# Stream half of a two-branch transformer kernel: k's projection, the squares, the rotated q and the row maximum in another order

### Which function is being tuned?

```python
def attn_layer(x, Wqkv, qs, ksc, Wo):
    qkv = x @ Wqkv                      # 128 -> 3 * 1024
    q, k, v = split(qkv)                # 16 heads of 64
    q = l2norm(q) * qs ; k = l2norm(k) * ksc
    q = q * cos * scale + rotate_half(q) * sin * scale
    k = k * cos * inv + rotate_half(k) * sin * inv
    # each window of 32 tokens sees itself and the window before
    sim = einsum(q, k) * 8.0 ; sim = where(mask, -max, sim)
    return softmax(sim) @ v @ Wo

def ffn_layer(x, g, bln, W1, b1, W2, b2):
    a, gate = split(layernorm(x) * g + bln) @ W1 + b1)
    return a * gelu(gate) @ W2 + b2

for i in range(6):
    x = attn_layer(shift_tokens(x), ...) + x
    x = ffn_layer(shift_tokens(x), ...) + x
```

### Which lines change?

- TensorE: k's projection of tile n + 3 is issued by banks. Bank 2's goes between the turning of q and the turning of k; bank 3's goes, in even halves, between the turning of k and v's projection, and in odd halves stays behind v's projection.
- ACT: in even halves the squares of k go from the head of the half to behind the copies of the turned context. The exponentials run over the even heads 0, 2, 4, 6 first, then 1, 3, 5, 7, then 8 to 15, and the first four wait only for the first bank's row maximum.
- DVE: the row maximum and its scaling are done by bank, two reductions and two scalings in place of one each. In odd halves the sum of the rotated q goes behind the MLP's centring. The normalised k goes ahead of the diagonal and of the row sums.

```diff
--- before.py
+++ after.py
@@ -1016,7 +1016,7 @@
             return steady(PLACE, 10 * TILES, what, l, t) + i + 1 + CREDIT
 
         H2 = BD // 2
-        N_STEPS, S_STEPS = 3 + 13 + 1, 3
+        N_STEPS, S_STEPS = 3 + 13 + 1, 4
 
         def within(l, t):
 
@@ -1431,11 +1431,16 @@
                                 pe.sem_inc(M["passed"], 1)
                         if exists(u, d + 1):
                             turn_q(u, d + 1)
+                        if exists(u, d + 3):
+                            project(u, d + 3, 1, (0,))
+                        if exists(u, d + 1):
                             turn_k(u, d + 1)
+                        if d == 0 and exists(u, d + 3):
+                            project(u, d + 3, 1, (1,))
                         if exists(u, d + 2):
                             project_v(u, d + 2)
-                        if exists(u, d + 3):
-                            project(u, d + 3, 1)
+                        if d == 1 and exists(u, d + 3):
+                            project(u, d + 3, 1, (1,))
                         if d == 1 and two is not None:
                             pe.wait_ge(s_xn, two + 1)
                             pe.sem_inc(M["passed"], 1)
@@ -1499,9 +1504,12 @@
                         out_of_ring(i, dst(slice(4 * i, 4 * i + 4)))
 
                 def exps(u, d):
-                    act.wait_ge(s_sub, tile(u, d) + 1)
+                    act.wait_ge(s_sub, 2 * tile(u, d) + 1)
                     act.sem_inc(M["passed"], 1)
-                    for h in range(BH):
+                    for i, h in enumerate((0, 2, 4, 6, 1, 3, 5, 7, *range(BH // 2, BH))):
+                        if i == 4:
+                            act.wait_ge(s_sub, 2 * tile(u, d) + 2)
+                            act.sem_inc(M["passed"], 1)
                         at = BANK * (6 + h % 2) + 2 * WIN * (h // 2)
                         ins = nc.scalar.activation(pe_[:, h, :], ps[:, at:at + 2 * WIN], ACT.Exp, bias=less[:, h:h + 1],
                                                    scale=rq[:, d % 2, h:h + 1])
@@ -1548,7 +1556,7 @@
                 def pair(u):
                     one, two = (behind(u, k) for k in (1, 2))
                     for d in range(PAIR):
-                        if exists(u, d + 2):
+                        if d == 1 and exists(u, d + 2):
                             squares(u, d + 2, 1)
                         if exists(u, d + 3):
                             stage(u, d + 3)
@@ -1556,6 +1564,8 @@
                             nc.scalar.activation(warm[:], M["eps"][:], ACT.Exp)
                         if exists(u, d - 1):
                             turned_out(CT_, u, d - 1, lambda c: ct[:, c, :])
+                        if d == 0 and exists(u, d + 2):
+                            squares(u, d + 2, 1)
                         if exists(u, d):
                             exps(u, d)
                             turned_out(PT_, u, d, lambda c: pt[:, c, :])
@@ -1656,20 +1666,21 @@
                 def row_max(u, d):
                     n = tile(u, d)
                     st = Steps(dve, s_2, S_STEPS * n)
-                    by_bank = lambda v: v.rearrange("p (c r) -> p r c", r=2)
+                    of_bank = lambda v, r: v.rearrange("p (c r) -> p r c", r=2)[:, r, :]
                     dve.wait_ge(s_s, 2 + n + 1)
                     dve.wait_ge(s_e, 2 * n + 2)
-                    st.did(V.tensor_reduce(by_bank(mxb[:]),
-                                           ps[:, BANK * 6:BANK * 8].rearrange("p (r c e) -> p r c e", r=2, e=2 * WIN),
-                                           AX.X, ALU.max))
-                    st.wait()
-                    V.scalar_tensor_tensor(out=less[:], in0=mxb[:], scalar=-1.0, in1=rq[:, d % 2, :],
-                                           op0=ALU.mult, op1=ALU.mult).then_inc(s_sub, 1)
+                    for r in range(2):
+                        st.did(V.tensor_reduce(of_bank(mxb[:], r),
+                                               ps[:, BANK * (6 + r):BANK * (7 + r)].rearrange("p (c e) -> p c e", e=2 * WIN),
+                                               AX.X, ALU.max))
+                        st.wait()
+                        V.scalar_tensor_tensor(out=of_bank(less[:], r), in0=of_bank(mxb[:], r), scalar=-1.0,
+                                               in1=of_bank(rq[:, d % 2, :], r), op0=ALU.mult, op1=ALU.mult).then_inc(s_sub, 1)
 
                 def row_sums(u, d):
                     n = tile(u, d)
                     st = Steps(dve, s_2, S_STEPS * n)
-                    st.n = 1
+                    st.n = 2
                     dve.wait_ge(s_e, 2 * n + 4)
                     st.did(V.tensor_reduce(sumb[:], pe_[:], AX.X, ALU.add))
                     st.wait()
@@ -1756,8 +1767,9 @@
                             hidden(three, 2)
                         if exists(u, d):
                             row_max(u, d)
+                        if ahead and even:
+                            rotated_q_sum(u, d + 2)
                         if ahead:
-                            rotated_q_sum(u, d + 2)
                             squares_summed(u, d + 2)
                         if even and three is not None:
                             dve.wait_ge(s_o, three + 1)
@@ -1774,6 +1786,8 @@
                             dve.sem_inc(M["passed"], 1)
                         if not even and one is not None:
                             centred(one)
+                        if ahead and not even:
+                            rotated_q_sum(u, d + 2)
                         if var:
                             dve.wait_ge(s_ve, two + 1)
                             dve.sem_inc(M["passed"], 1)
@@ -1781,12 +1795,13 @@
                             norms(u, d + 2, NORMS if var else 2 * BH)
                         elif var:
                             newton(Steps(dve, s_3, 12 * (two - (GROUPS_B - 3))), 2 * BH, NORMS)
+                        if ahead:
+                            normed_k(u, d + 2)
                         if var:
                             diagonal(two)
                         if exists(u, d):
                             row_sums(u, d)
                         if ahead:
-                            normed_k(u, d + 2)
                             scaled_q(u, d + 2)
                         if exists(u, d):
                             context(u, d)
```

### What did one profiled run look like?

How to read it: one execution, slowest core, us unless ns; L and a number is a source line. 1 busy time by engine, 2 the same in 40 slices (tenths; PEclk the granted TensorE clock), 3 DMA queues, 4 the chain that set the end, 5 groups by cost and what they waited for, 6 DMA issues and landing times. The chain is left out here.

```text
span 3607.2 us, 109689 instructions
## 1 busy us (share of the span) xinstructions
PE 2799.8 (78%) x41202; PEld 1922.3 (53%) x41203; DVE 2911.4 (81%) x5796; ACT 2974.2 (82%) x5825; POOL 808.5 (22%) x576
## 2 busy tenths in 40 slices
PE   5266666666666666667899999999999999999986
PEld 3044444444444444444566666666666666666664
DVE  5799999999999999967777777777777777777773
ACT  3899999999999999945777778787877778787774
POOL 0000000000000000014443443434343434434340
PEclk7555555555555555568999999999999999999998
DMA  0000000000000000012222222222222222222221
GB/s 22 7 8 8 8 7 8 7 7 7 7 8 8 8 8 8 4 47 54 57 58 70 58 58 72 56 63 54 74 53 59 69 59 64 50 74 54 64 50 35
DMA packets 93508, 134.37 MB, mean 37 GB/s; under 512 B 32512, under 2 KB 34688, under 8 KB 92928
## 3 DMA queue, kind: packets, MB, share of 16 engines
q1 hardware_dynamic: 93312, 131.89, 14.9%
HBM read 20.62 MB, written 1.05 MB: 6 GB/s over the span
## 5 line engine op out<-in xcount | busy, mean ns | idle before, releaser
L371 PE MATMUL ps<-q_stack,k_stack 72*128 72x128 bf16 x2048 | 415.4, 290 | 294.1 <-ACT exps_t_a L438 290.4
L423 ACT ACTIVATE junk_act<-scores,points 128x1024 bf16<-128x1024 f32 x512 | 582.2, 1147 | 34.5 <-DVE points L500 34.4
L371 PEld LDWEIGHTS ps<-q_stack,k_stack 72*128 72x128 bf16 x2048 | 276.2, 136 | 382.4 <-issue 367.0
L1506 ACT ACTIVATE exps_b<-ps,less_max,rnorm_q_scaled 128x64 f32<-128x64 f32 x1536 | 464.1, 440 | 18.8 <-DVE less_max L1666 17.3
L1185 POOL TENSOR_TENSOR k_cos<-k_normed,rotary_scaled 128x1024 f32<-128x1024 f32 x96 | 226.3, 2358 | 897.9 <-PE ps L1267 650.6
L373 PE MATMUL ps<-minus_ident,drops 128*128 128x128 bf16 x2048 | 421.5, 293 | 0.0
L358 PE MATMUL ps<-k_stack,q_stack 72*128 72x512 bf16 x512 | 230.0, 568 | 225.6 <-DVE scores L470 206.1
L1248 PE MATMUL ps<-w_qkv,x_tile 128*128 128x512 f32 x768 | 385.4, 605 | 23.7 <-DMA w_o<-b_wo 17.0
L657 POOL COPY v_head<-v_a 128x64 f32<-128x64 f32 x32 | 7.5, 236 | 1508.4 <-PE ps L386 1478.3
L470 DVE TENSOR_SCALAR_CACHE_REDUCE scores<-ps 128x1024 f32<-128x1024 f32 x256 | 309.8, 1219 | 35.6 <-PE ps L358 34.7
L438 ACT ACTIVATE exps_t_a<-ps 128x512 f32<-128x512 f32 x512 | 279.5, 593 | 38.8 <-PE ps L373 38.8
(11 more groups left out here) (208 smaller groups left out, 6498.5 us busy)
## 6 DMA issues: line engine op xcount, KB each, us to landing
v_windows<-v_tok SPq DMA_DIRECT2D x1536, 64.0 KB, 2.0
w_qkv<-b_wqkv SPq DMA_DIRECT2D x18, 512.0 KB, 3.6
q_stack<-q_parts SPq DMA_DIRECT2D x288, 16.0 KB
k_stack<-k_parts SPq DMA_DIRECT2D x288, 16.0 KB
w_o<-b_wo SPq DMA_DIRECT2D x6, 512.0 KB, 3.6
w<-b_w SPq DMA_DIRECT2D x6, 341.0 KB, 3.1
w<-b_w SPq DMA_DIRECT2D x6, 192.0 KB, 2.9
x<-x_t SPq DMA_DIRECT2D x1, 1024.0 KB, 4.9
```

The source lines that it names most:

```text
L371: nc.tensor.matmul(out, ks[:, n % SLOTS, P * c:P * (c + 1)], qs[:, n % SLOTS, P * j:P * (j + 1)], start=True, stop=False)
L423: nc.scalar.activation(junk_a[:, j % 2, :], S[:, g, j, :], ACT.Sign, bias=at, accum_out=cnt[:, g, k, j:j + 1]).then_inc(s_ct, 1)
L1506: ins = nc.scalar.activation(pe_[:, h, :], ps[:, at:at + 2 * WIN], ACT.Exp, bias=less[:, h:h + 1], scale=rq[:, d % 2, h:h + 1])
```

### How long did it take before?

| | before |
|---|---|
| median of 3 runs | 3607.56 us |
| profiled execution, its own time | 3609.04 us |
| its span | 3607.2 us |
| mean granted TensorE clock, whole span | 0.802 |
| 1620 to 3560 us: granted clock | 0.99 |
| 1620 to 3560 us: PE busy | 1760.61 of 1940 us |
| 1620 to 3560 us: ACT busy | 1507.94 us |
| 1620 to 3560 us: DVE busy | 1454.46 us |
| 1620 to 3560 us: POOL busy | 786.06 us |
| masks' matmul (start of a half), three in a row | 2601.20, 2620.10, 2640.92 us |

### Did it help?

Change in run time: +1.2%.

| | before | after |
|---|---|---|
| median | 3607.57 us (4 runs) | 3653.90 us (3649.53 to 3655.66, 4 runs) |
| profiled execution, its own time / its span | 3609.04 / 3607.2 us | 3655.66 / 3653.9 us |
| masks to masks, even half | 18.90 us | 17.46 us |
| masks to masks, odd half | 20.82 us | 23.14 us |
| the pair | 39.72 us | 40.60 us |

The change makes the kernel slower: the ratio is 1.0123, with a 95% interval of 1.0108 to 1.0137. The granted clock of the stretch of the stream is 0.99 in both traces. The halves moved in opposite directions: 0.88 us more per pair, times 48 pairs, is 42 of the 46 us; the other 4 lie outside the pairs shown and were not followed up.

What follows compares the result with a forecast made beforehand. The prediction took a chain passing between engines to bound the stream. Odd-half delays eat both halves' gains: about 0.5 us more per pair, 48 pairs, 24 us, shaded to half, giving 3619 us, range 3575 to 3642.

Steps and rivals of the forecast that it cites:

- v's last copy some 0.7 us later: Odd halves, on ACT: turning of k ends about 1.2 us later, v's last copy 0.7, table load and first gelu 0.6.
- Shading: Whole stream: the summed loss of 24 us was shaded to half, since every term is small beside its error.
- TensorE stands for 1.1 us: Odd halves: TensorE waits 1.1 us for the normalised k ahead of k's projection, then takes 0.94 us for the bank.
- the normalised k came at the time forecast: Odd halves, DVE: without the row sums ahead (1.22 us), the normalised k ends 1.2 us earlier, near 2633.1.
- DVE must still wait for the output projection: Odd halves: the output projection, which ended at 2627.1, limits the normalised k's gain to 1.2 us.
- The next scores start some 0.6 us earlier: Even halves: filled TensorE gaps (about 0.45 us) and sooner turned probabilities (about 0.15 us) bring the next scores 0.6 us earlier.
- the idle times beside the rows: Even halves: TensorE idles 0.25 us ahead of k's turning and about as much behind; k's projection fills about 0.45 us.
- Odd halves gain about 0.3 us up to the exponentials: Odd halves: about 0.3 us gained up to the exponentials and 0.4 us up to the turning of q.
- If the normalised k is ready when the turning of q ends: Odd halves, strongest way to the other side: all gaps filled, 0.8 us less per pair, 3569 us; faster by over 0.2%: 0.36.

### Why was the prediction wrong?

The direction was right, and so was the mechanism: TensorE stands still for the normalised k in odd halves. The size was not: 3619 us were forecast, with a range of 3575 to 3642, and 3653.9 were measured. "From the start of the pair" means below from the masks of the even half, at 2601.20 us in the kernel before and at 2629.83 in the changed one.

**The main cause of the outcome.** In odd halves the change puts a bank of k's projection ahead of the turning of k, and TensorE must wait there for VectorE's normalised k: 43.2 us in 40 waits over the stream. The turning of k then starts 32.94 us from the start of the pair, where it was 31.73, and the pair takes 0.88 us more. With the old order put back in odd halves alone the kernel took 3605.75 us, as much as before (ratio 0.9992, 0.9982 to 1.0003). With the new order kept and the normalised k made 1.1 us earlier it took 3613.34. Everything else in the change about pays for itself.

**"v's last copy some 0.7 us later": the step that failed.** The forecast let the turning of k end 1.2 us later than before, v's last copy, which comes behind it on ACT, only 0.7 us later, the table load and the first gelu 0.6 us later, and so the pair 0.5 us later. No term stood behind the half microsecond that was to go between the turning of k and v's copy, and it did not go: from the start of the turning of k to the end of v's last copy it was 4.06 us before and 4.01 us after. From the start of the pair, the turning of k ended 1.10 us later (33.98 against 32.88), v's last copy 1.16 us later (36.95 against 35.79) and the table load started 1.15 us later. Only behind the load was something made up: the gelu had waited 0.28 us for TensorE and no longer did, and it started 0.88 us later. The pair ended 0.88 us later: 42 us over 48 pairs, where 24 had been summed up.

**Shading.** The sum gave 24 us and was halved to 12 for its uncertainty; measured were 46. The halving had no term behind it. Of the 34 us that are missing, the step above is 18 and the halving 12.

**"TensorE stands for 1.1 us" in odd halves.** It stood for 0.98 us, and this step held. That the normalised k came at the time forecast was luck in part. The forecast took the row sums off its way, 1.2 us, and left the output projection, which VectorE adds to the stream ahead of it, where it had been. The normalised k did end 1.26 us earlier from the start of the pair (31.86 against 33.12), but 1.06 us of this were there already when VectorE reached that addition (25.58 against 26.64). The way behind it became only 0.20 us shorter, as the sum of the rotated q (1.35 us) had been put into the place of the row sums.

**"DVE must still wait for the output projection".** In the changed kernel it did not: the projection ended at 2654.90 us, and VectorE's reduction of the squares, which stands behind the held-up scaling (below), only at 2655.50. Nor did the projection stay where it was: from the start of the pair it ended 0.84 us earlier (25.07 against 25.91), though 0.60 us later after the masks of its half (7.61 against 7.01). In the shorter even half v's projection ends right ahead of the masks, so ACT's second copy of v ends 0.90 us behind the masks (it had ended 0.82 us ahead of them), and the shift, the squares, the copies of x and the context copies, which the output projection needs, follow it.

**"The next scores start some 0.6 us earlier" in even halves.** The term was too small: the even half lost 1.44 us. Ahead of the turning of q went 0.46 us, where 0.15 had been forecast: the context copies, no longer behind the squares, start 3.13 us after the masks in place of 3.59, and what follows is earlier by as much. From the turning of q to the next masks went 0.98 us, where 0.45 had been forecast from the idle times beside the rows. Those idle times are only part of a gap: the turning of k had started 1.34 us after that of q, and with other work between them one step starts every 0.9 us. No run has either part alone. The larger gain did not reach the end of the pair, because the odd half then waits for the normalised k; of the 2.32 us that the odd half grew, 1.44 only take back what the even half had gained.

**"Odd halves gain about 0.3 us up to the exponentials".** This step failed too, but it is not what made the forecast too low. The exponentials came 1.30 us later after the masks (5.31 against 4.01). GpSimd starts on the next k 0.32 us after the turning of k in the even half has ended, in both kernels, and the shorter even half moved the masks nearer to that end. GpSimd's sum of 2.35 us then ran from 2.82 to 5.16 us after the masks, where before it had been over at 3.85. VectorE's scaling of the row maximum, due at 2.94, was held until the sum ended: 2.24 us in place of 0.17. The Trainium skill, "SBUF — State Buffer", section "Who interferes with whom", says that a VectorE instruction with two SBUF inputs contends with a GpSimd instruction that reads SBUF, and that the one that issues second blocks until the first finishes. The trace agrees: both ended within 0.02 us of each other, and with the sum cut into eight the scaling took 0.37 us.

With the sum cut into eight and nothing else altered, the exponentials started 4.45 us after the masks: 0.86 us of the 1.30 was the held-up scaling, and the rest ACT, which came to them only after its context copies. The turning of q started 0.67 us sooner, but VectorE then waited 1.71 us for the output projection, and the normalised k ended only 0.08 us sooner. The kernel took 3645.62 us, still slower than before: ratio 1.0107 (1.0090 to 1.0124) against 1.0123 (1.0108 to 1.0137), two intervals that overlap. The held-up scaling has its price where TensorE does not wait for the normalised k: with the old order of odd halves back, the same cut brought the kernel from 3605.75 to 3566.35 us.

**The other side.** "If the normalised k is ready when the turning of q ends" the forecast was 3569 us. That it was ready (3613.34 us) was not enough; the kernel that reached 3566.35 had the freed scaling and the old order of odd halves. The new order with both the early normalised k and the freed scaling was not run.

### What carries over to other kernels?

Before a consumer is moved forward in an in-order engine, find the moment of its own input, measured from the start of the same stage, and what sets that moment. Then follow the delay to the end of the stage by the distances that the trace shows: a delay shrinks on its way only where a wait is there to absorb it. A step that is moved off one place in a chain must not land in the chain that the moved consumer now waits for. A stage that is shortened shifts its neighbours against engines that run on their own clock of events: look for short two-input VectorE instructions that come to lie under a long GpSimd instruction, and cut the long one if it can't be moved. Two waits in parallel chains hide each other, so test them one by one and together: here one was worth 8 us at most alone and 39 us once the other was gone.

### What did the runs show of the hardware?

- GpSimd's sum over 128x1024 took 2.35 us as one instruction and 3.35 us as eight of 128x128, and in the eight a VectorE instruction that came in between was held 0.2 us rather than 2.1. The longer GpSimd time cost nothing that could be seen.
- An instruction with one SBUF tensor as its input was held too. In the kernel with the order of odd halves put back, the scaling of q's norms, 0.11 us otherwise, lay under GpSimd's product of 2.37 us and took 1.96 us, ending with it (2639.85 and 2639.82 us):

```profile
2637.45 2.37 POOL L1185 TENSOR_TENSOR k_cos<-k_normed,rotary_scaled 128x1024 f32<-128x1024 f32 x1 [5.80 <-PE ps L1267]
...
2637.89 1.96 DVE L1654 TENSOR_SCALAR rnorm_q_scaled<-rnorm 128x16 f32<-128x16 f32 x1
```

  The Trainium skill, "SBUF — State Buffer", section "Who interferes with whom", lists this kind of instruction (`tensor_scalar`) among those that can take the shared port in a two-port mode. The trace agrees in that it was held to the end of the GpSimd instruction. It was off the path here.
- A reduction that reads PSUM was not held in the changed kernel: the one of the row maximum took 0.69 us from 2649.51 us, as elsewhere, under a GpSimd product that lasted to 2650.03.
